# Expert gating in two parts, the first inside the last step series of the attention

## What was changed

Gating is split into two parts, batches 0 to 5 and batches 6 and 7. The first part's `choose` stands behind step 4 of the last series on VectorE, `place` and the weights of batch 0 behind step 8. The dispatch of batches 0 to 4 is placed between the flush's products on TensorE, and its drains between the flush's drains on ScalarE. The second part follows the logits of batch 7. The slot weights use a ratio gate2/gate1 and a constant 1 with three buffers, and gate1 is multiplied in at the final residual, per tile. GpSimd's copies of the tokens are gone (TensorE reads them in place), the constants are made before the step series, and the last batch is normalised on VectorE. All loops over batches in the dispatch are unrolled. Cut to its core:

```diff
 # VectorE
+            def choose(k, tally):
+                part, wide, many = slices(k)
+                link = tally.link
+                link(nc.vector.tensor_reduce(part(gmx), part(logits), AX.X, ALU.max))
+                nc.vector.tensor_tensor(part(shifted), part(logits), wide(gmx), ALU.subtract).then_inc(shifted_ready, 1)
+                dve.wait_ge(expd_ready, k + 1)
+                link(nc.vector.tensor_reduce(part(gmx), part(expd), AX.X, ALU.add))
...
+                first_of(part(raw), gate1, least1, part(m1), part, wide, link)
...
+                first_of(part(rest), gate2, least2, part(m2), part, wide, link)
+                nc.vector.tensor_copy(m12[k][:, many:2 * many], part(m2).rearrange("p t e -> p (t e)")).then_inc(m12_ready, 1)
+                link(nc.vector.reciprocal(part(ratio), part(gate1)))
+                tally.mark(nc.vector.tensor_tensor(part(ratio), part(ratio), part(gate2), ALU.mult))
+                link(nc.vector.tensor_scalar(part(gate1), part(gate1), gates[:, 3:4], None, ALU.mult))
+            def place(k, tally):
...
+                dve.wait_ge(cum_filled, k + 1)
+                # counts, positions and slots of the part's tiles, as before
+            def second_slots(b, tally):
+                for q in range(QT):
+                    u = QT * b + q
+                    m = tally.mark(nc.vector.tensor_scalar(second[:, q, :], iota_slot, slot2[:, u:u + 1], ratio[:, u:u + 1],
+                                                           ALU.is_equal, ALU.mult))
+                dve.wait_ge(tally.sem, m)
+            def both_slots(b, tally):
+                if b >= 3:
+                    dve.wait_ge(cB_filled, b - 2)
+                for q in range(QT):
+                    u = QT * b + q
+                    m = tally.mark(nc.vector.scalar_tensor_tensor(comb[b % 3][:, q, :], iota_slot, slot1[:, u:u + 1], second[:, q, :],
+                                                                  ALU.is_equal, ALU.add))
+                dve.wait_ge(tally.sem, m)
+                nc.vector.tensor_scalar(disp[b % 3], comb[b % 3], 0.0, None, ALU.not_equal).then_inc(comb_ready, 1)
+            def weights(b, tally):
+                second_slots(b, tally)
+                both_slots(b, tally)
 # VectorE, step series (body)
+                        if h == 4 and not maxi:
+                            dve.wait_ge(post_drained, post(b, "logits") + 1)
+                            dve.wait_ge(gconst_ready, 4)
+                            choose(0, fast)
+                        if h == 8 and not maxi:
+                            place(0, fast)
+                            weights(0, fast)
                         if h in (6, 7) and prev:
                             divide(post(b, ("back0", "back1")[h - 6]), 1 - p, h - 6)
 # VectorE, flush
                 body(B - 1, 1, True, False, False)
+                weights(1, fast)
+                weights(2, fast)
                 divide(post(B, "back0"), 1, 0)
                 divide(post(B, "back1"), 1, 1)
+                weights(3, fast)
                 residual3(post(B, "out"), B - 1, fast)
+                second_slots(4, fast)
+                normalise7()
+                both_slots(4, fast)
+                weights(5, fast)
                 dve.wait_ge(post_drained, POSTS)
+                choose(1, fast)
+                place(1, fast)
+                weights(6, fast)
+                weights(7, fast)
 # ScalarE, step series
+                        if h == 5 and isinstance(b, int) and b == B - 1:
+                            exponentials(0)
 # TensorE, step series
                         if h in (6, 7) and prev:
                             back(post(b, ("back0", "back1")[h - 6]), b - 1, h - 6)
+                        if h == 8 and not maxi:
+                            cumulate(0)
 # TensorE, flush
                 tokens3(post(B, "tokens"), B - 2)
+                tokens_to_slots(0)
                 logits3(post(B, "logits"))
+                low_T(0)
                 back(post(B, "back0"), B - 1, 0)
                 back(post(B, "back1"), B - 1, 1)
+                high_T(0)
+                tokens_to_slots(1)
                 attention_T(post(B, "aoT"), 1)
+                low_T(1)
                 project3(post(B, "out"))
-                tokens3(post(B, "tokens7"), B - 1)
+                high_T(1)
+                dispatch(2)
+                tokens_to_slots(3)
+                last_tokens3(post(B, "tokens7"))
+                low_T(3)
                 logits3(post(B, "logits7"))
+                high_T(3)
+                dispatch(4)
+                cumulate(1)
+                for b in range(5, B):
+                    dispatch(b)
 # VectorE, residual after the experts
-                nc.vector.scalar_tensor_tensor(xt, bank[4 + p][:, 0:S].rearrange("p (t d) -> p t d", d=D), gates[:, 3:4], xt,
-                                               ALU.mult, ALU.add).then_inc(x4_ready, 1)
+                for q in range(QT):
+                    xt = x_sb[:, ds(2 * g + q, 1), :].rearrange("p a d -> p (a d)")
+                    last = nc.vector.scalar_tensor_tensor(xt, bank[4 + p][:, 128 * q:128 * q + 128], gate1[:, ds(2 * g + q, 1)], xt,
+                                                          ALU.mult, ALU.add)
```

More of the change, by code:

```diff
@@ L63, in build @@
     HF = HC - 1
+    EARLIER = B - 2
+    PARTS = ((0, EARLIER), (EARLIER, B))
     EPS = 1e-5
@@ L169, in build @@
         kaug = [k[:, 0:HP * TAIL].rearrange("p (h k) -> p h k", h=HP) for k in kflat]
+        at_queries = two.at
         qaug = [two.take([128, HP, 2, S], bf16) for p in range(2)]
@@ L174, in build @@
         qaug_sides = [w.rearrange("p (h r s) -> p h r s", h=HP, r=2) for w in qaug_words]
+        at_values = two.at
         vall = two.take([TP, B, 4 * D])
+        at_split = two.at
         qf, kf = two.take([128, S]), two.take([128, TAIL])
@@ L235, in build @@
         tri.at = max(tri.at, two.at)
-        comb2 = [tri.take([128, QT, E * CAP]) for p in range(2)]
-        hidt = [comb2[p].rearrange("p t k -> p (t k)")[:, 0:B * CAP] for p in range(2)]
-        glt = [tri.take([128, B * CAP]) for p in range(2)]
+        comb = [tri.take([128, QT, E * CAP]) for n in range(3)]
         fin = Carver(high)
-        fin.at = at_mask
+        second = fin.take([128, QT, E * CAP])
+        disp = [None, None, fin.take([128, QT, E * CAP])]
+        assert fin.at == at_mask
         combT = fin.take([128, B, E * CAP // 128 * S])
[L242 to L246, removed]
         gl = [fin.take([128, B * CAP]) for p in range(2)]
@@ L251, in build @@
         outT = [fin.take([128, S]) for p in range(2)]
+        hidt = [fin.take([128, B * CAP]) for p in range(2)]
+        glt = [fin.take([128, B * CAP]) for p in range(2)]
+        assert fin.at <= at_queries
+        fin.at = at_queries
+        disp[0:2] = [fin.take([128, QT, E * CAP]) for p in range(2)]
+        assert fin.at <= at_queries + HP * S
+        fin.at = at_values
+        xT = fin.take([128, E, B * CAP])
+        assert fin.at == at_split
+        iota_slot = fin.take([128, E * CAP])
         iota_e, shifted, expd, raw, equal, cand, m1, m2, rest, pos1, pos2, kept, work = (
             fin.take([128, NT, E]) for _ in range(13))
-        m12 = fin.take([128, 2 * NT * E], bf16)
+        m12 = [fin.take([128, 2 * QT * (hi - lo) * E], bf16) for lo, hi in PARTS]
         count1 = fin.take([128, B, E])
         upper, allones = fin.take([128, 128], bf16), fin.take([128, 128], bf16)
-        gmx, gate1, gate2, least1, least2, keep1, keep2, place1, place2, slot1, slot2 = (fin.take([128, NT]) for _ in range(11))
+        gmx, gate1, gate2, ratio, least1, least2, keep1, keep2, place1, place2, slot1, slot2 = (fin.take([128, NT]) for _ in range(12))
         PS = stack.enter_context(nc.psum_tensor("PS", [128, 4096], fp32))
@@ L706, in _ @@
                 fold(0)
+                for p in range(2):
+                    pool.wait_ge(q_saved[p], 48 * (B // 2))
+                    pool.wait_ge(k_saved[p], 48 * (B // 2))
+                gate_constants()
                 for i in fast.loop(0, B // 2 - 1, 6):
@@ L713, in _ @@
                 normalise3(B - 2, fast)
[L714 to L740, removed]
+                last_rstd(fast)
             def take_slots(g, p, again):
@@ L855, in drain_logits, with exponentials, drain_xT, drain_comb @@
                                      ACT.Copy).then_inc(post_drained, 1)
+            def exponentials(k):
+                act.wait_ge(shifted_ready, k + 1)
+                tiles = slice(QT * PARTS[k][0], QT * PARTS[k][1])
+                nc.scalar.activation(expd[:, tiles, :], shifted[:, tiles, :], ACT.Exp).then_inc(expd_ready, 1)
+            def drain_xT(b):
+                act.wait_ge(xT_filled, b + 1)
+                nc.scalar.activation(xT[:, :, CAP * b:CAP * b + CAP], bank[b % 2].rearrange("p (e c) -> p e c", e=E), ACT.Copy).then_inc(xT_drained, 1)
```

(185 more changed lines are left out.)

75 lines of the change are left out of this document (40 added, 35 removed).

## The computation

```python
x = x + tanh(g_xattn[1]) * L1_xattn(layernorm(x), ctx, ctx, mask, ...)
x = x + tanh(g_ffn[1]) * L1_ffn(layernorm(x), router_w, w0, w1, wo)

def L1_ffn(inputs, router_w, w0, w1, wo):        # G = 8 groups (batches), S = 256, E = 8, C = 64
    logits = einsum('GSM,ME->GSE', x, router_w)
    raw = softmax(logits); idx1 = argmax(raw); m1 = one_hot(idx1); gate1 = sum(raw * m1)
    rest = raw * (1 - m1); idx2 = argmax(rest); m2 = one_hot(idx2); gate2 = sum(rest * m2)
    p1 = cumsum(m1, tokens) - m1;  m1 *= p1 < C
    p2 = cumsum(m2, tokens) - m2 + sum(m1, tokens);  m2 *= p2 < C
    combine = gate1 * one_hot(idx1, slot p1) + gate2 * one_hot(idx2, slot p2)   # [G, S, E, C]
    dispatch = combine != 0
    expert_inputs = einsum('GSEC,GSM->EGCM', dispatch, x)
    hidden = gelu(expert_inputs @ w0) * (expert_inputs @ w1)
    return einsum('EGCM,GSEC->GSM', hidden @ wo, combine)
```

## The kernel as it stood

| what | value |
|---|---|
| time, median of 3 runs | 664.73 us (663.70 to 666.41) |
| profiled execution, its own time | 662.97 us |
| its span | 661.2 us |
| PE busy (share) | 561.0 us (85%) |
| VectorE busy (share) | 409.5 us (62%) |
| ScalarE busy (share) | 260.3 us (39%) |
| GpSimd busy (share) | 141.6 us (21%) |

### One profiled run, no edit

How to read it: one execution, slowest core, us unless ns; L and a number is a source line. 1 busy time by engine, 2 the same in 40 slices (tenths; PEclk the granted TensorE clock), 3 DMA queues, 4 the chain that set the end, 5 groups by cost and what they waited for, 6 DMA issues and landing times.

```text
span 661.2 us, 9362 instructions
## 1 busy us (share of the span) xinstructions
PE 561.0 (85%) x2940; PEld 277.6 (42%) x2970; DVE 409.5 (62%) x909; ACT 260.3 (39%) x389; POOL 141.6 (21%) x213
## 2 busy tenths in 40 slices
PE   7796859889976789999999999995077999999987
PEld 3564536556653223333333333333044444444456
DVE  3469687788887888777777787411789222222233
ACT  1441313433430036666657666781023322222211
POOL 1183344334442400010210102202112000000031
PEclk9898989999997569999999999996579999999999
DMA  8542224335610101111111111200000011222002
GB/s 324 224 138 71 71 49 150 125 113 156 192 38 24 48 4 49 48 34 34 32 48 47 32 32 32 101 37 1 0 0 0 0 68 68 75 97 96 0 1 63
DMA packets 31011, 45.03 MB, mean 68 GB/s; under 512 B 3064, under 2 KB 27264, under 8 KB 29824
## 3 DMA queue, kind: packets, MB, share of 16 engines
q1 hardware_dynamic: 30256, 40.76, 19.5%
q10 hardware_dynamic: 720, 3.83, 1.4%
HBM read 35.26 MB, written 9.12 MB: 67 GB/s over the span
## 4 chain that ended last, share of the span: by engine, by line
PE 41%; issue 25%; DVE 24%; ACT 3%; DMA 2%; POOL 2%; SPq 2%; DVEq 1%; POOLq 0%; ACTq 0%
PE PS L1848 8%; PE PS L1833 7%; PE PS L1688 6%; PE PS L1516 5%; DVE low L1223 3%; PE PS L2016 2%; DMA high<-mask_rows 2%; PE PS L1537 2%; DVE qscale L1053 2%; PE PS L1552 2%; DVE nmax L1011 2%; DVE high L1047 1%; PE PS L1858 1%; PE PS L1664 1%; DVE high L1056 1%
## 5 line engine op out<-in xcount | busy, mean ns | idle before, releaser
L1223 DVE TENSOR_REDUCE low<-PS 128x1 f32<-128x400 f32 x256 | 141.0, 570 | 29.6 <-PE PS L1688 26.0
L897 ACT ACTIVATE high<-PS 100x1024 f32<-100x1024 f32 x128 | 127.2, 1024 | 43.9 <-PE PS L1833 43.6
L1688 PE MATMUL PS<-high 125*128 125x400 bf16 x256 | 90.8, 365 | 19.6 <-DVE low L1223 18.0
L1848 PE MATMUL PS<-high 100*32 100x256 f32 x1024 | 81.0, 390 | 0.9 <-ACT low L887 0.6
L1458 DVE TENSOR_TENSOR high<-PS,high 128x512 f32<-128x512 f32 x40 | 27.7, 692 | 77.2 <-PE PS L1975 77.2
L1833 PE MATMUL PS<-high 128*128 128x512 bf16 x226 | 71.5, 387 | 2.5 <-issue 0.5
L1688 PEld LDWEIGHTS PS<-high 125*128 125x128 bf16 x256 | 25.9, 101 | 75.4 <-DVE low L1223 42.2
L1516 PE MATMUL PS<-low 128*128 128x512 f32 (+1 forms) x128 | 51.2, 546 | 3.4 <-ACT low L780 2.7
L1552 PE MATMUL PS<-low 128*128 128x256 f32 (+1 forms) x208 | 52.3, 398 | 0.0
L942 ACT ACTIVATE high<-PS 128x512 f32<-128x512 f32 x40 | 23.9, 597 | 69.3 <-PE PS L1971 69.3
L780 ACT ACTIVATE low<-PS,nmax 128x1601 f32<-128x1601 f32 x16 | 25.5, 1592 | 53.3 <-DVE nmax L1011 53.3
(11 more groups left out here) (216 smaller groups left out, 745.6 us busy)
## 6 DMA issues: line engine op xcount, KB each, us to landing
low<-in_experts_dram SPq DMA_DIRECT2D x8, 1080.0 KB, 4.9
low<-in_ctx_tiles_dram SPq DMA_DIRECT2D x8, 832.0 KB, 5.2
low<-in_ctx_cols_dram SPq DMA_DIRECT2D x8, 800.5 KB, 4.4
high<-k_parts SPq DMA_DIRECT2D x32, 150.0 KB
high<-q_parts SPq DMA_DIRECT2D x32, 96.0 KB
high<-in_mask_head_dram ACTq DMA_DIRECT2D x1, 2400.0 KB, 12.3
k_parts<-high SPq DMA_DIRECT2D x8, 300.0 KB, 2.4
k_parts<-high SPq DMA_DIRECT2D x8, 200.0 KB, 2.6
```

The costliest lines, as they stand in the source:

```text
L897: nc.scalar.activation(probs8[0:TP, h % 8, :], ST[h % 2][0:TP, :], ACT.Exp).then_inc(P_ready, 1)
L1223: nc.vector.tensor_reduce(nm[p][:, at:at + 1], ring.bank(k)[:, 0:TAIL], AX.X, ALU.max, negate=True).then_inc(ring_drained, 1)
L1688: nc.tensor.matmul(claim(ring)[:, 0:TAIL], qaug[p][0:RN, pair, r, 128 * q:128 * q + 128], kaug[p][0:RN, pair, :], start=True, stop=True).t ...
L1848: last = nc.tensor.matmul(PV[32 * j:32 * j + 32, :], vaug[p][:, t, h, :], probs8[0:TP, slot, at:at + S], start=t == 0, stop=t == 3)
```

## On the chip

Run time went down by 2.9%.

The changed kernel takes 645.55 us (median of 4 runs, 645.04 to 647.46) against 664.92 before (median of 4 as well), 19.4 us less: a ratio of 0.9713, with a 95% interval of 0.9685 to 0.9741. Its profiled execution took 645.8 us with a span of 644.1 us, 17.1 us under the span before (661.2); that earlier execution was about 2 us faster than the median of its kernel. The forecast was 643 us, 636 to 652.

The account below looks back on a forecast made before the run. Between the last logits and the first expert, VectorE was taken to bound the kernel. Moving the expert start from 515 to 491 gains 24 us, less 2 for the low clock: 664.7 less 22 is about 643 us, range 636 to 652.

Parts of the forecast that it names:

- the stall in the step series: Last step series: TensorE, needing the first division before the second set of transposes, stalls about 5 us behind the early choice.
- The mis-sized step: Between attention and experts: the first expert product starts at 491 instead of 515, 24 us earlier.
- the forecast 452: End of the step series: batch 6 is projected at about 449.5 and its residual ends near 452.
- From that residual to the end of the weights of batch 5: VectorE after 452: weights 1 to 5 take 15 us, divisions, residual and normalisation 4, ending at 471.
- The second gating: After 471: the last four tiles of gating keep most instructions but shrink from 12.0 to about 9 us, ending at 480.
- weights 6 and 7: VectorE after the gating of the last tiles: the weights of the last two batches end at 486.
- the last dispatch and drains: Just before the experts: the last dispatch and its drains, partly at the low clock, end at 491.
- four steps: Last step series before the change: four steps took 5.1 us from the logits product at 430.2 to 435.94.
- The 2 us taken off for the low clock: Start of the experts: 2 us deducted from the 24 us gain because experts begin at the low clock.
- the 22 forecast: Whole kernel: 22 us net gain, from 664.7 to about 643 us.
- The rival: Flush: TensorE stays at the low clock, experts at half clock bring about 670 us; a slower result had chance 0.02.

## Looking back

### Why the prediction was right, and where its sum was off

The forecast was 643 us, within 636 to 652; 645.55 us was measured. Its frame held: VectorE sets the pace between the attention and the experts, the early choice stalls TensorE, and the first expert starts much earlier.

**The main cause of the gain** is the serial stretch between the last router logits and the first expert product, which VectorE sets. It fell from 51.9 to 21.5 us, while the last logits came 12 us later. The gain has two halves of about the same size. With the new gating and dispatch put wholly behind the last logits, as before the change, the kernel took 654.93 us: 9.4 us come from cheaper work alone, mostly from the slot weights (3.10 us a batch against 4.26 on average). The other half, some 10 us (a ratio of 0.9713 against 0.9865), comes from the overlap, and only from both of its parts together: with gating early but the dispatch products behind the flush's, the kernel took 655.17 us. There the stall in the step series was paid for, but VectorE ran out of its three buffers and stood 6.82 us.

**The stall in the step series** was forecast as 5 us, since the two divisions queue behind the choice; 4.12 us of idle TensorE were measured, and TensorE fell to the low clock behind it (0.66 granted on average over 440 to 450). The forecast counted the whole delay as lost. With the divisions issued inside the choice the stall went and the kernel took 643.02 us; the residual of batch 6 came only 3.3 us earlier, counted from the start of the choice, because VectorE had to finish placement and the first weights before it.

**The mis-sized step** is "the expert start moves from 515 to 491, 24 us". It moved to 496.78, 18.45 us. Two terms were missing, and the others were near:
- Entering the attention's branch cost about 3 us that no term held. TensorE stood 3.58 us there, 0.54 us before the change, and the logits of batch 5 came 3.2 us later. So the residual of batch 6 ended at 455.4 instead of the forecast 452. With the gating code left out of the branch that is not taken, on three engines, TensorE stood 0.58 us, these logits came as early as before the change (430.75 against 430.85), the residual ended at 451.3, and the kernel took 642.97 us.
- From that residual to the end of the weights of batch 5 the forecast had 19 us, and 22 were measured. The forecast had no wait in it, but VectorE stood idle for 2.8 us: 1.27 in front of the first division of batch 7, 0.75 in front of the second, 0.66 for GpSimd's part in the normalisation of batch 7. Its selections and sums beside GpSimd took 0.8 us more. The transposes that the first division waits for stand behind GpSimd's normalisation of batch 6, which took 4.4 us instead of 2.8 while VectorE made weights beside it, and behind the first gathering products on TensorE (1.88 us); which of the two cost the 1.27 us is not shown.
- The second gating took 8.1 us against 9 forecast, weights 6 and 7 took 6.3 against 6, the last dispatch and drains 5.1 against 5.

One reading in the forecast is off without much effect: four steps take 5.1 us from the drain of the logits at 430.85 to 435.94; from the logits product at 430.2 it is 5.7.

**The 2 us taken off for the low clock** were not lost in the experts: the low clock fell on the last dispatches (2.97 us for four products against 1.88 at full clock), and the experts ran at full clock. But 1.35 us were lost behind the experts. About 1.2 of them went where the first transposes and products of the combine ran at a lower clock (0.87 granted over 620 to 630; 2.71 us for eight products, 1.99 before the change). The rest was lost later, where the residual is now done per tile.

**Luck** had a part in the total. In the two profiled executions the gain is 17.1 us, 4.9 less than the 22 forecast; the medians lie 19.4 us apart, because the profiled execution of the kernel before was about 2 us faster than its median. So the time came within 2.6 us of the forecast, though the expert start came 5.8 us later than forecast.

**The rival**, TensorE at the low clock through the whole flush, did not come about: over 450 to 480 the granted clock was 1.00, with the dispatch on TensorE there. It did fall in the run with the dispatch behind the flush, to 0.58 over 460 to 470, and the first gathering took 3.76 us.

### What to carry to other kernels

When serial work is both made cheaper and moved under other work, put the cheaper work back in the old place and time it: here each half was worth 9 to 10 us. Work moved early gains only as far as its consumer moves with it; with three buffers the producer stood still as soon as the consumer stayed behind. Before a block is put in front of a short operation that another engine waits for, look for gaps inside the block: here the two divisions fitted in and the stall of 4.12 us went, though the kernel's time moved by only 2.5 us, which two overlapping intervals do not fully settle.

### What the runs showed of the hardware that was not expected

**Code that never runs cost time.** Unrolled dispatch in the branch that is not taken made the entry into the other branch slower by about 3 us on TensorE and on VectorE, each by itself: with TensorE's part taken out its gap fell from 3.58 to 0.54 us and VectorE's of 2.95 us came to light; with both out (and ScalarE's part) the gaps were 0.58 and 0.61 us. It does not hang on where the code falls alone: three runs that changed other code and kept TensorE's long branch kept the gap, at 3.53 to 3.95 us. The Trainium skill ("Runtime: NRT & Kernel Launch", Instruction fetch mechanics) says that a taken branch whose target lies outside the instructions already fetched has to wait until the target's page is fetched. The trace agrees in that the gap went with the code that is jumped over. It agrees in one more record: over 229 to 244 us the DMA queue of instructions q8 made two transfers in the changed kernel, and one each in the kernel before, with TensorE's part taken out, and with all three parts taken out. The other such queue, q14, made 3, 1, 3 and 2 in the same order. That the engines waited for such a transfer is inferred from this, not shown, since the records do not say which engine a transfer is for.

**VectorE and GpSimd slowed each other.** The normalisation of batch 6 on GpSimd, in the timeline of the changed kernel, with VectorE's selections and sums of weights 1 and 2 beside it:

```profile
455.30 0.97 DVE L1392 TENSOR_SCALAR high<-high 128x512 f32<-128x512 f32 x2
...
455.83 0.92 POOL L677 TENSOR_TENSOR low<-x_sb,mv 128x256 f32<-128x256 f32 x1
456.31 1.65 DVE L1402 SCALAR_TENSOR_TENSOR low<-high 128x512 f32<-128x512 f32 x2
456.71 1.15 POOL L679 TENSOR_TENSOR rstd<-ve,neghalf 128x2 f32<-128x2 f32 x1
458.08 1.07 POOL L682 TENSOR_TENSOR low<-low,rstd 128x256 f32<-128x256 f32 x1
458.60 1.59 DVE L1392 TENSOR_SCALAR high<-high 128x512 f32<-128x512 f32 x2
```

And the same instructions of GpSimd with all gating behind the flush, where VectorE was idle:

```profile
447.96 0.61 POOL L676 TENSOR_TENSOR low<-x_sb,mv 128x256 f32<-128x256 f32 x1
448.53 0.70 POOL L678 TENSOR_TENSOR rstd<-ve,neghalf 128x2 f32<-128x2 f32 x1
...
449.46 0.61 POOL L681 TENSOR_TENSOR low<-low,rstd 128x256 f32<-128x256 f32 x1
```

GpSimd's 0.61 us became 0.92 and 1.07, its 0.70 became 1.15, VectorE's two selections, 1.00 us elsewhere, took 1.59, and its two sums 1.65 instead of 1.42. The Trainium skill ("SBUF — State Buffer", Who interferes with whom) has the two engines share a pair of ports that one instruction holds until it ends; the trace agrees with that, since instructions on both sides grew and GpSimd's did not where VectorE was idle. That the ports are the cause is not shown by a run of its own.
